# Row sums of the chosen tokens' softmax by TensorE products with ones, and value sets cleared by ScalarE

## The chip, the cores and the metric

The kernel runs on the eight cores of one Trainium2 chip. Cores 0 to 3 work on the first sequence of the batch and 4 to 7 on the second. No core waits for another: each gets the same data with the 128 model columns rotated so that its own 32 come first, computes nearly everything, and writes its 32 columns of the output. The time is device microseconds of the slowest core; lower is better.

## The reference

Input x is 2 sequences of 1024 tokens with 128 columns. Three layers follow one another, each behind a layer norm:

```python
x = x + 0.5 * ffn(layernorm(x))
x = x + attention(layernorm(x))     # 16 heads of 8 columns, rope, causal
x = x + 0.5 * ffn(layernorm(x))     # the same weights again
```

`ffn` is a routed transformer block. A router weighs every token; the 127 best of the 1024 are gathered, in the order of their places. On these alone:

```python
q, kk = rope(heads(hn @ wq)), rope(heads(hn @ wk))     # hn = rmsnorm(x_sel)
sc = einsum(q, kk) / sqrt(8) + mask_of_the_chosen
a = softmax(sc, axis=-1)
x1 = x_sel + einsum(a, heads(hn @ wv)) @ wo
x2 = x1 + gelu(rmsnorm(x1) @ w1) @ w2
```

and the result, times the token's weight, is put back at its place. The division by the softmax's row sum is what the first half of the change computes in another way.

## The kernel before

The program is written by hand, one instruction stream per engine, each with its own waits on semaphores. An engine runs its stream strictly in this order, so whatever stands behind a waiting instruction waits too. Every stream has the same stages: `ffn(0)`, the attention in the middle (from about 50 to 200 us), and `ffn(1)`.

**The start of `ffn(f)`.** VectorE compares the router weights of all tokens in pairs (`compare`, line 662), and TensorE sums the comparisons (`ranks`). VectorE adds both to each token's rank (`rcol`, line 680) and writes for each of eight blocks of tokens a 128x128 matrix that is 1 where token and rank meet (`slots_t`, line 682). TensorE multiplies these with the normalised tokens (`gather`); the product is the chosen tokens in `xs` (line 691). ScalarE takes them turned (`ht`, line 935), TensorE makes queries and keys, and ScalarE copies the turned keys (`kt`, line 938) and queries.

**The chosen softmax.** Scores come in four groups of four heads, one PSUM bank each. VectorE adds the mask and takes the negated row maximum (line 731). ScalarE takes the exponential of each head (line 956) and, through `accum_out`, its row sum into a column of `prob_sum`. TensorE turns the exponentials (`prob_turned`, line 1167), VectorE copies three groups of them to `pt` (`turned`, line 737) and ScalarE the last. In `outputs(q)` TensorE makes two things in one bank: four products of `prob_rec` (the inverted sums of line 744, each column broadcast to 32) with the identity, which lay the reciprocals out over 32 partitions per head (line 1175), and four products of values `vs` with `pt` (line 1182). In `normalise_chosen(q)` VectorE copies the former to SBUF (`o_rec`, line 749) and multiplies the latter by it (line 751). The order of VectorE's stream is what sets the pace here:

```python
for q in range(3):
    sums_inverted(q)
    turned(q)
    if q:
        normalise_chosen(q - 1)
sums_inverted(3)
normalise_chosen(2)
normalise_chosen(3)
```

TensorE then needs all four `ot` groups for x1 and its turned copy, and the rest of the layer follows one step at a time: second norm, w1, gelu, w2, and the rows put back.

**Values and their clears.** `vs` holds the chosen tokens' values, 8 columns of each 32, and `v_set` those of the attention in the middle, with a 1 in the ninth column; the rest must be zero. In `ffn(0)`'s time POOL clears both with memsets (lines 552 to 554), after it has made the rope angles. ScalarE writes values into `vs` at line 952 (it waits for `vs_clear`) and into `v_set` at line 1013 (`v_set_clear`), just before the attention's scores. In this time ScalarE loads the exponential's table by an `early_exp` (line 930) and then has nothing to do until `ht`.

## Time and profile before

| | |
|---|---|
| median of 3 runs | 239.96 us (239.89 to 240.45) |
| the profiled execution's own time | 240.51 us |
| its span, first to last instruction | 238.8 us on core 3 (236.2 to 238.8 over the cores) |
| busy on core 3 | TensorE 90%, VectorE 75%, ScalarE 54%, POOL 29% |
| chain that ended last, share of the span | TensorE 64%, VectorE 16%, ScalarE 7%, DMA 4% |
| granted TensorE clock, mean | 0.968 to 0.978 over the cores |

All times within a profile count from its span's start. The profiled execution took 1.7 us more than its longest span; that part lies before the first and after the last instruction. The chain is followed back from the last instruction, at each step to what released it, so its shares add up to the span. The granted clock is a share of TensorE's full 2.4 GHz, so that 0.50 is 1.2 GHz.

### The profile page before, as it was taken

To read this page: it belongs to the slowest core of one execution; us is meant where nothing else is said; L and a number is where in the kernel's file an instruction comes from. 1 tells how busy PE (TensorE), PEld (TensorE's weight loads), DVE (VectorE), ACT (ScalarE), POOL (GpSimd) and SP (SyncE) were. 2 spreads that over 40 slices of the span, in tenths; PEclk is the share of its full clock that TensorE was granted. 3 is DMA by queue.
4 is the path that set the end of the run, shared out by engine and by line. 5 is a ranking of instruction groups with operands and counts; after the bars stand their busy time and mean duration, and the time that the engine had idled before them with its cause. 6 is when DMAs were issued, how large, how long until landed. Compare 5 with 4: busy or idle time off the path is not lost.

```text
span 238.8 us, 5000 instructions; the slowest of 8 cores (236.2 to 238.8 us)
## 1 busy us (share of the span) xinstructions
PE 215.8 (90%) x1781; PEld 117.7 (49%) x1781; DVE 178.4 (75%) x599; ACT 128.3 (54%) x303; POOL 68.6 (29%) x135
## 2 busy tenths in 40 slices
PE   6576999898885999999999999999999999789995
PEld 2336967653342433424354344345445655377672
DVE  6898587464875899999979969878840188886943
ACT  3630278304450035817957858767879953205931
POOL 4884290022563104130023023014115451005000
PEclk9996799999997799999999999999999999999999
DMA  3992000000257432303101001000000000000000
GB/s 99 244 308 63 0 3 3 0 0 0 69 154 207 121 100 59 110 0 109 45 5 49 0 5 51 3 0 5 2 6 0 3 1 3 0 0 3 1 3 22
DMA packets 6774, 11.08 MB, mean 46 GB/s; under 512 B 2172, under 2 KB 4572, under 8 KB 6493
## 3 DMA queue, kind: packets, MB, share of 16 engines
q1 hardware_dynamic: 6749, 10.76, 15.1%
q8 instruction: 14, 0.23, 0.4%
q14 instruction: 11, 0.09, 0.1%
HBM read 8.86 MB, written 1.70 MB: 44 GB/s over the span
## 4 chain that ended last, share of the span: by engine, by line
PE 64%; DVE 16%; ACT 7%; DMA 4%; issue 4%; SPq 3%; POOL 2%; DVEq 0%
PE psum L1079 44%; PE psum L1395 14%; DVE parts_cmp L662 4%; ACT shared L956 4%; DVE hidden L868 3%; DMA rb<-in_rb 2%; DVE slots_t L682 2%; DMA k<-qk_parts 2%; PE psum L1167 1%; PE psum L1409 1%; DVE scr L647 1%; SPq L418 1%; POOL rstd L521 1%; SPq L397 1%; PE psum L1175 1%
## 5 line engine op out<-in xcount | busy, mean ns | idle before, releaser
L868 DVE CUSTOM_DVE_ANT_0 hidden<-psum,diagmask 128x128 bf16<-128x128 f32 (+7 forms) x128 | 89.0, 754 | 13.5 <-PE psum L1079 7.3
L1039 ACT ACTIVATE shared<-psum 128x512 f32<-128x512 f32 x108 | 56.8, 607 | 12.0 <-PE psum L1079 11.5
L1079 PE MATMUL psum<-k,q 72*128 72x512 bf16 (+1 forms) x192 | 51.6, 341 | 4.3 <-DMA k<-qk_parts 3.4
L1079 PE MATMUL psum<-q,k 75*128 75x512 bf16 (+2 forms) x192 | 46.7, 327 | 0.3 <-DVE rope_c L881 0.3
L1079 PE MATMUL psum<-ones 128*128 128x512 bf16 x121 | 36.3, 412 | 2.1 <-DVE ones L796 2.1
L1079 PEld LDWEIGHTS psum<-k,q 72*128 72x128 bf16 x192 | 15.6, 100 | 28.9 <-DVE mx L868 16.6
L1395 PE MATMUL psum<-shared,v 128*32 128x256 f32 (+1 forms) x480 | 28.6, 362 | 0.2 <-ACT rope_c L1056 0.2
L1079 PEld LDWEIGHTS psum<-q,k 75*128 75x128 bf16 x192 | 16.7, 97 | 19.8 <-ACT shared L1039 5.3
L593 POOL TENSOR_SCALAR_AFFINE_SELECT shared<-shared 128x512 f32<-128x512 f32 x24 | 14.9, 634 | 31.2 <-ACT shared L1039 30.2
L1039 ACT ACTIVATE parts_cmp<-psum 128x512 f32<-128x512 f32 x36 | 19.2, 602 | 2.8 <-PE psum L1079 2.6
L1395 PEld LDWEIGHTS psum<-shared,v 128*32 128x32 f32 x480 | 13.0, 109 | 11.7 <-issue 4.6
L1079 PEld LDWEIGHTS psum<-ones 128*128 128x128 bf16 x121 | 11.9, 105 | 12.6 <-issue 4.3
L604 POOL CAST max_of<-mx 128x16 bf16<-128x16 f32 x8 | 1.6, 196 | 48.4 <-DVE mx L868 41.5
L1050 ACT ACTIVATE shift<-psum 48x128 bf16<-48x128 f32 x8 | 2.1, 267 | 23.1 <-PE psum L1079 23.1
L662 DVE SCALAR_TENSOR_TENSOR parts_cmp<-psum,xn,later 128x512 bf16<-128x512 f32 (+7 forms) x16 | 12.0, 813 | 0.7 <-PE psum L1093 0.7
L956 ACT ACTIVATE shared<-shared,nmx 128x127 f32<-128x127 f32 x32 | 12.3, 386 | 0.1
L528 POOL TENSOR_TENSOR rs<-ms,neghalf 128x1 f32<-128x1 f32 x4 | 2.3, 564 | 32.0 <-DVE ms L668 32.0
L915 ACT ACTIVATE xn<-xa,nmr,rstd 128x128 f32<-128x128 f32 x16 | 6.5, 482 | 8.3 <-POOL nmr L523 8.3
L521 POOL TENSOR_TENSOR rstd<-veps,neghalf 128x4 f32<-128x4 f32 x6 | 6.2, 1038 | 16.2 <-DVE veps L641 16.2
L868 DVE DVE_READ_ACCUMULATOR2_ANT mx<- 128x1 f32 x128 | 10.7, 83 | 0.0
L1395 PE MATMUL psum<-parts_cmp,v 128*32 128x256 f32 (+1 forms) x160 | 10.3, 362 | 0.0
L1079 PE MATMUL psum<-xn,slots_t 128*128 128x141 f32 x32 | 6.3, 371 | 4.0 <-DVE slots_t L682 4.0
(202 smaller groups left out, 324.5 us busy)
## 6 DMA issues: line engine op xcount, KB each, us to landing
q<-qk_parts SPq DMA_DIRECT2D x24, 96.0 KB
k<-qk_parts SPq DMA_DIRECT2D x24, 96.0 KB
qk_parts<-parts_cmp SPq DMA_DIRECT2D x12, 128.0 KB, 2.4
masks<-in_masks SPq DMA_DIRECT2D x1, 1024.0 KB, 9.1
rope_c<-in_rope SPq DMA_DIRECT2D x1, 1024.0 KB
xa<-in_x SPq DMA_DIRECT2D x2, 256.0 KB, 3.0
fw<-in_fw SPq DMA_DIRECT2D x2, 256.0 KB, 6.4
fwo<-in_fwo SPq DMA_DIRECT2D x1, 256.0 KB, 5.5
```

The source lines that it names most:

```text
L397: sp.dma_start(q_set[HD * PARTS * a:HD * PARTS * (a + 1), g, h].rearrange("p j t -> p (j t)"), src.unsqueeze(1).to_broadcast([HD, PARTS, H ...
L418: sp.dma_start(qk_scr[which, h, :, :, p].rearrange("g d j t -> (g d) j t"), parts[:, which, p, cols]).then_inc(stored_parts[which][h][p], 16)
L521: P.tensor_tensor(half(rstd, h), half(veps, h), neghalf[:, 0:HB], ALU.pow).then_inc(rstd_ready, 1)
L593: last = P.affine_select(out=v, in_=v, compare_op=ALU.is_ge, fill=0.0, base=0, pattern=[[0, HG], [1, 128]], channel_multiplier=-1)
L662: V.scalar_tensor_tensor(cmp[:, CMP_AT[k]:CMP_AT[k + 1]], wrow[:, 128 * k:T], xn[:, k, AUX_W:AUX_W + 1], later[:, 0:T - 128 * k], ALU.is_l ...
L682: V.tensor_scalar(slots_t[:, k], iota_row[:], rcol[:, k:k + 1], None, ALU.is_equal).then_inc(slots_t_ready, 1)
L868: V.tensor_tensor_reduce(out=junk_v[:, x % 3, 0:n], in0=psum[:, first_bank:first_bank + (n + 511) // 512].rearrange("p a c -> p (a c)")[:, ...
L915: last = A.activation(xn[:, k, 0:D], x[:, k], ACT.Identity, bias=nmr[:, k:k + 1], scale=rstd[:, k:k + 1])
L956: last = A.activation(prob[:, h, 0:KEEP], sc[:, h, 0:KEEP], ACT.Exp, bias=nmx[:, h:h + 1], scale=-1.0, accum_out=prob_sum[:, h:h + 1])
L1039: A.activation(p_buf[e % CHUNKS_KEPT][:, n * m:n * m + n, 0:512 // n], bank(BANK_OF["st", e, m][0]).rearrange("p (j q) -> p j q", j=n), AC ...
L1079: return M.matmul(out, w, m, start=start, stop=stop)
L1395: last = M.matmul(psum[VW * j:VW * j + VW, OUTPUT_BANK, q:q + hi - lo], v_set[:, kb, HG * g + j], p_buf[e % CHUNKS_KEPT][:, j, lo:hi], sta ...
```

## The change

ScalarE's exponentials no longer give sums. TensorE makes them: for each head a product of ones (127 x 32) with the turned exponentials `pt`, written where the products of `prob_rec` went, so that every one of a head's 32 partitions holds the sums of its 128 queries. VectorE inverts them as it takes them out of PSUM: `V.reciprocal` over 128x128 in place of the copy. The small reciprocals, `prob_sum`, `prob_rec` and their semaphore are gone. `outputs(q)` waits for the turned copy before its first product. And the clears of `vs` and `v_set` are copies of ones with scale 0 on ScalarE, behind `early_exp`.

```diff
@@ POOL, ahead of ffn(0) @@
             P.memset(ones_row[:], 1.0)
 
-            P.memset(vs[:].rearrange("p h w -> p (h w)"), 0.0).then_inc(vs_clear, 1)
-            step(P.memset(v_set[:].rearrange("p n h w -> p (n h w)"), 0.0))
-            P.memset(v_set[:, :, :, HD].rearrange("p n h -> p (n h)"), 1.0).then_inc(v_set_clear, 1)
             ffn(0)
@@ VectorE @@
-                def sums_inverted(q):
-
-                    hs = slice(HG * q, HG * q + HG)
-                    ve.wait_ge(exp_ready, 5 * f + (q + 1 if q < 3 else 5))
-                    V.reciprocal(prob_rec[:, hs], prob_sum[:, hs]).then_inc(prob_rec_ready, 1)
-
                 def normalise_chosen(q):
 
                     ve.wait_ge(o_ps, G * f + q + 1)
-                    V.tensor_copy(o_rec[:, q], bank(OUTPUTS[q], 128, 256)).then_inc(o_rec_ready, 1)
+                    V.reciprocal(o_rec[:, q], bank(OUTPUTS[q], 128, 256)).then_inc(o_rec_ready, 1)
                     ve.wait_ge(o_rec_ready, G * f + q + 1)
                     V.tensor_tensor(ot[:, q], bank(OUTPUTS[q], 0, 128), o_rec[:, q], ALU.mult).then_inc(ot_ready, 1)
 
                 for q in range(3):
-                    sums_inverted(q)
                     turned(q)
                     if q:
                         normalise_chosen(q - 1)
-                sums_inverted(3)
                 normalise_chosen(2)
                 normalise_chosen(3)
@@ ScalarE, ffn(0) behind early_exp, and the exponentials @@
+                    A.activation(vs[:].rearrange("p h w -> p (h w)"), ones_set[:, 0:H * VW], ACT.Copy, scale=0.0).then_inc(vs_clear, 1)
+                    for k in range(0, NB, 2):
+                        A.activation(v_set[:, k:k + 2].rearrange("p n h w -> p (n h w)"), ones_set[:], ACT.Copy,
+                                     scale=0.0).then_inc(v_set_clear, 1)
+                    ac.wait_ge(v_set_clear, NB // 2)
+                    A.activation(v_set[:, :, :, HD].rearrange("p n h -> p (n h)"), ones_set[:, 0:NB * H], ACT.Copy).then_inc(v_set_clear, 1)
+
                 ac.wait_ge(ht_ps, f + 1)
...
-                    last = A.activation(prob[:, h, 0:KEEP], sc[:, h, 0:KEEP], ACT.Exp, bias=nmx[:, h:h + 1], scale=-1.0,
-                                        accum_out=prob_sum[:, h:h + 1])
+                    last = A.activation(prob[:, h, 0:KEEP], sc[:, h, 0:KEEP], ACT.Exp, bias=nmx[:, h:h + 1], scale=-1.0)
@@ TensorE @@
                 def outputs(q):
 
-                    pe.wait_ge(prob_rec_ready, G * f + q + 1)
-                    for j in range(HG):
-                        h = HG * q + j
-                        M.matmul(psum[VW * j:VW * j + VW, OUTPUTS[q], 128:256], prob_rec[:, h:h + 1].to_broadcast([128, VW]), ident[:],
-                                 start=True, stop=True)
                     if q < 3:
                         pe.wait_ge(pt_ready_v, 3 * f + q + 1)
                     else:
                         pe.wait_ge(pt_ready_a, 2 * (f + 1))
+                    for j in range(HG):
+                        M.matmul(psum[VW * j:VW * j + VW, OUTPUTS[q], 128:256], ones_row[0:KEEP, 0:VW], pt[0:KEEP, HG * q + j],
+                                 start=True, stop=True)
```

Behind ScalarE's early exponential, `ht` was the next in its stream. Before:

```order
L930 ACTIVATE early_exp<-red 128x1 [waits trig_ready]
L935 ACTIVATE ht<-psum,ln 128x128 [waits loaded_f,ht_ps]
L938 ACTIVATE kt<-psum 128x128 [waits kt_ps]
L940 ACTIVATE qt<-psum 128x128 [waits qt_ps]
L943 ACTIVATE shared<-kt,headmask 128x128 [waits kt_ready]
```

With the change six instructions stand between, the last of them behind a wait:

```order
L919 ACTIVATE early_exp<-red 128x1 [waits trig_ready]
L921 ACTIVATE vs<-ones 128x512
L923 ACTIVATE v<-ones 128x1024 x4
L926 ACTIVATE v<-ones 128x128 [waits v_set_clear]
L931 ACTIVATE ht<-psum,ln 128x128 [waits loaded_f,ht_ps]
L934 ACTIVATE kt<-psum 128x128 [waits kt_ps]
```

VectorE's stream from the first turned copy to the last product of a layer (`shared` is here `pt` at 127x512 and `o_rec` at 128x128, `umask` is `ot`), before:

```order
L744 RECIPROCAL prob_rec<-prob_sum 128x4 [waits exp_ready]
L749 COPY shared<-psum 128x128 [waits o_ps]
L751 TENSOR_TENSOR umask<-psum,shared 128x128 [waits o_rec_ready]
L749 COPY shared<-psum 128x128 [waits o_ps]
L751 TENSOR_TENSOR umask<-psum,shared 128x128 [waits o_rec_ready]
```

These five rows are its end; the whole of it is now:

```order
L734 COPY shared<-psum 127x512 [waits pt_ps] x2
L740 RECIPROCAL shared<-psum 128x128 [waits o_ps]
L742 TENSOR_TENSOR umask<-psum,shared 128x128 [waits o_rec_ready]
L734 COPY shared<-psum 127x512 [waits pt_ps]
L740 RECIPROCAL shared<-psum 128x128 [waits o_ps]
L742 TENSOR_TENSOR umask<-psum,shared 128x128 [waits o_rec_ready]
L740 RECIPROCAL shared<-psum 128x128 [waits o_ps]
L742 TENSOR_TENSOR umask<-psum,shared 128x128 [waits o_rec_ready]
L740 RECIPROCAL shared<-psum 128x128 [waits o_ps]
L742 TENSOR_TENSOR umask<-psum,shared 128x128 [waits o_rec_ready]
```

The four small reciprocals are gone, and a 128x128 reciprocal stands in each place of a 128x128 copy; the order is else the same.

## Rows read from the trace of the kernel before

**Rows 1.** Span and mean granted clock of three of the eight cores.
```profile
core 3: 238.8 us, clock 0.970
core 5: 238.4 us, clock 0.968
core 6: 236.2 us, clock 0.971
```

**Rows 2.** Core 3, timeline from 16.5: start us, us, engine, line, operation.
```profile
16.53 3.51 POOL L553 MEMSET v<- 128x4096 f32 x1
17.16 4.20 DVE L682 TENSOR_SCALAR slots_t<-iota_row,rcol 128x128 f32<-128x128 f32 x8
20.17 4.13 PE L1079 MATMUL psum<-xn,slots_t 128*128 128x141 f32 x16 [3.32 <-DVE slots_t L682]
```

**Rows 3.** Core 3, lines 680, 935, 938: ns min/median/max, first and last start.
```profile
L680 DVE TENSOR_TENSOR rcol<-psum,before_row x2: 166/166/167, 17.0 to 209.1; 128x8 f32<-128x8 f32 x2
L935 ACT ACTIVATE ht<-psum,ln x2: 368/368/368, 25.8 to 213.0; 128x128 f32<-128x128 f32 x2
L938 ACT ACTIVATE kt<-psum x2: 278/278/278, 28.7 to 215.9; 128x128 f32<-128x128 f32 x2
```

**Rows 4.** Core 3, window 22 to 23 us; after POOL comes the granted clock.
```profile
22.00:23.00 1.00, 1.00 (x6) 1.00 (x6) 0.79 (x2) 0.00 (x0) 0.00 (x0) 0.50 0.17 16
```

**Rows 5.** Core 6: VectorE's timeline, line 938, and window 12 to 13.
```profile
19.79 0.17 DVE L680 TENSOR_TENSOR rcol<-psum,before_row 128x8 f32<-128x8 f32 x1 [2.23 <-PE psum L1079]
L938 ACT ACTIVATE kt<-psum x2: 277/278/279, 26.6 to 213.4; 128x128 f32<-128x128 f32 x2
12.00:13.00 1.00, 1.00 (x7) 0.66 (x6) 1.00 (x7) 0.47 (x1) 0.74 (x4) 0.50 0.96 277
```

**Rows 6.** Core 5, lines 680 and 938, then line 682 of core 0.
```profile
L680 DVE TENSOR_TENSOR rcol<-psum,before_row x2: 167/167/167, 18.7 to 208.7; 128x8 f32<-128x8 f32 x2
L938 ACT ACTIVATE kt<-psum x2: 278/278/278, 28.5 to 215.5; 128x128 f32<-128x128 f32 x2
L682 DVE TENSOR_SCALAR slots_t<-iota_row,rcol x16: 267/282/2146, 17.7 to 208.5; 128x128 f32<-128x128 f32 x16
```

**Rows 7.** Core 3, timeline of the first chosen softmax, ScalarE and VectorE.
```profile
33.30 0.38 ACT L956 ACTIVATE shared<-shared,nmx 128x127 f32<-128x127 f32 x1
33.69 0.38 ACT L956 ACTIVATE shared<-shared,nmx 128x127 f32<-128x127 f32 x1
37.49 0.29 DVE L749 COPY shared<-psum 128x128 f32<-128x128 f32 x1
38.42 0.69 DVE L737 COPY shared<-psum 127x512 f32<-127x512 f32 x1 [0.23 <-PE psum L1167]
40.66 0.29 DVE L751 TENSOR_TENSOR umask<-psum,shared 128x128 f32<-128x128 f32 x1
40.87 0.28 DVE L749 COPY shared<-psum 128x128 f32<-128x128 f32 x1
41.19 0.29 DVE L751 TENSOR_TENSOR umask<-psum,shared 128x128 f32<-128x128 f32 x1
```

**Rows 8.** Core 3, both reciprocals, and line 881: ns min/median/max.
```profile
L744 DVE RECIPROCAL prob_rec<-prob_sum x8: 166/167/173, 35.9 to 226.7; 128x4 f32<-128x4 f32 x8
L879 DVE RECIPROCAL zrec<-psum x8: 247/255/258, 109.2 to 196.6; 128x16 f32<-128x16 f32 x8
L881 DVE TENSOR_TENSOR rope_c<-psum,zrec x8: 291/291/292, 109.5 to 196.9; 128x128 f32<-128x128 f32 x8
```

**Rows 9.** Core 3, ScalarE: early exponential (timeline), line 983, group of line 943.
```profile
16.43 0.20 ACT L930 ACTIVATE early_exp<-red 128x1 f32<-128x1 f32 x1
L983 ACT ACTIVATE diagmask<-ones x1: 1056/1056/1056, 2.1 to 2.1; 128x1024 bf16<-128x1024 bf16 x1
L943 ACT ACTIVATE shared<-kt,headmask 128x128 f32<-128x128 f32 x8 | 2.5, 396 | 0.0
```

**Rows 10.** Core 3, timeline: the gather of the second feed-forward layer.
```profile
209.63 2.20 PE L1079 MATMUL psum<-xn,slots_t 128*128 128x141 f32 x16 [0.65 <-DVE slots_t L682]
```

More of the change, by code:

```diff
@@ L253, in build @@
         ms, rs = (sb(n, [128, 2]) for n in ("ms", "rs"))
-        nmx, prob_sum, prob_rec = (sb(n, [128, H]) for n in ("nmx", "prob_sum", "prob_rec"))
+        nmx = sb("nmx", [128, H])
         umask = sb("umask", [128, MB, 128])
@@ L325, in build @@
         pt_ps, pt_ready_v, pt_ready_a = sem("pt_ps"), sem("pt_ready_v"), sem("pt_ready_a")
-        prob_rec_ready, o_ps, o_rec_ready, ot_ready = sem("prob_rec_ready"), sem("o_ps"), sem("o_rec_ready"), sem("ot_ready")
+        o_ps, o_rec_ready, ot_ready = sem("o_ps"), sem("o_rec_ready"), sem("ot_ready")
         x1_ps, x1_ready, x1t_ps, x1t_ready, rs_row_ps, hid_ps = sem("x1_ps"), sem("x1_ready"), sem("x1t_ps"), sem("x1t_ready"), sem("rs_row_ps"), sem("hid_ps")
@@ L1011, in values @@
                 ac.wait_ge(v_ps, h + 1)
-                ac.wait_ge(v_set_clear, 1)
+                ac.wait_ge(v_set_clear, NB // 2 + 1)
                 A.activation(half(v_set, h)[:, :, :, 0:HD].rearrange("p n h w -> p (n h) w"),
```

## The prediction

> **What bounds the kernel now.** I read the table of cores first. Eight cores run the same program on their own columns, and the time is the slowest one's: 238.8 us on core 3, 238.4 on core 5, but 236.2 on core 6 [rows 1]. The profiled execution took 240.51 us, so 1.71 us lie around its longest span, and it stands 0.55 us over the median of 239.96.
>
> Then the timeline of the start. POOL's memset of `v_set` fills 16.53 to 20.04. VectorE's eight `slots_t` comparisons begin at 17.16 and take 4.20 us, and TensorE's gather, which needs them, starts only at 20.17 after 3.32 us of idling [rows 2]. The chip then grants 0.50, the lower level of 1.2 GHz [rows 4], and the gather takes 4.13 us. The second layer does the same work with no memset beside it: gather 2.20 us [rows 10], and from the rank column (line 680) to the turned keys (line 938) 6.8 us, against 11.7 in the first layer [rows 3]. So the clear of a buffer that only the attention needs costs core 3 some 4.9 us here.
>
> Last I read the chosen softmax, which is the same in both layers. ScalarE starts an exponential every 0.39 us, and VectorE handles turned copies and pairs of copy and product that normalise a group of four heads; the last pair ends at 41.48 [rows 7]. x1 and everything behind it waits for that pair.
>
> **The change, part by part.**
>
> *Clears to ScalarE.* POOL has nothing else to do then, no DMA moves, so the comparisons run as in the second layer. ScalarE is free from 16.63 [rows 9]. It now issues one clear of 512 elements, four of 1024 and one write of 128 ones. 1024 take 1.06 us [rows 9] and 128 take 0.28 (line 938) [rows 3], so 512 take 0.65 by the line between them: 5.2 us end to end, less six overlaps of 0.1 (eight instructions of 396 ns fill 2.5 us [rows 9]), and a wait of the last for the four. The queue is free at about 21.3. Queued behind is `ht`, due 3.9 us after the rank column [rows 3], at 20.9: it is 0.4 us late, and the keys follow 2.9 us behind it, at 24.2 instead of 28.7. **Core 3 gains 4.5 us and comes to 234.3.**
>
> *But the slowest core changes.* On core 6 the rank column itself comes at 19.8, after a wait of 2.23 us for rank sums that TensorE ran at 0.50, and its keys at 26.6 [rows 5]. That is 6.8 us later, what the second layer takes anyway: the memset was nearly over when the comparisons began, so core 6 gains nothing and stays at 236.2. Core 5 has its rank column at 18.7 and will have its keys at 25.5 instead of 28.5 [rows 6], 235.4. The other five had a stall in the first comparison like core 0's 2.15 us [rows 6] (four of them a longer one, of about 3 us) and the slow gather behind it; without both they end under 234.5. **Term: 238.8 to 236.2, -2.6 us**, where core 3 alone would say -4.5.
>
> *Exponentials without sums.* A similar activation without accumulator repeats every 0.3 us [rows 9], not 0.39 [rows 7], so the last of 16 ends about 1.3 us earlier. Up to the second group TensorE is busy with scores and turned slots, so the first pair on VectorE still starts at 37.49. The gain counts only if VectorE isn't late after that.
>
> *Sums by ones.* The ones products have the shape and number of the value products they stand ahead of, and replace as many with `prob_rec`: nothing on TensorE. They now wait for the turned copy instead of a small reciprocal, and behind them TensorE's queue holds the value products, which waited for that copy already, and the next group's transposes, which the wait could hold up by the length of four small products.
>
> *The reciprocal.* Four small ones per layer (0.17 us each [rows 8]) go, two of them into waits. Instead each of four copies of 128x128 (0.28 us [rows 7]) becomes a reciprocal of 128x128. No row has one of this width. The low end is the copy's 0.28, if each element costs what a copy's does. The high end is the 16-element row scaled by width, 0.255 x 8 = 2.04 us. Between them the two reciprocal rows decide, as they are the same instruction: 167 ns for 4 elements, 255 for 16 [rows 8], 7.3 ns an element over a fixed 0.14. For 128: 0.255 + 112 x 0.0073 = **1.08 us**, 0.8 more than the copy.
>
> The Trainium skill (VectorE: DVE Perf Modes, "First, the fixed hardware budget") says that Reciprocal is an iterative divide with a repeat count of 8. At eight cycles of that page's 0.96 GHz an element, an estimate, it would take 1.19 us and the sum would end at 242.3.
>
> From 37.49 VectorE now has four pairs and one turned copy without a gap. A pair is the reciprocal, 0.04 to the product and 0.21 until the next may start; the turned copy adds 0.69 less 0.08 of overlap; the last product adds 0.08 [rows 7]. 37.49 + 4 x (1.08 + 0.25) + 0.61 + 0.08 = 43.50, against 41.48. **Term: +2.02 us a layer, +4.0 for two**, and all of the exponentials' gain is hidden under it. At 1.0 us a reciprocal it is +3.4, at 1.19 +4.9.
>
> **Sum.** 236.2 + 4.0 + 1.71 - 0.55 = **241.4 us**, 0.6% slower. A measurement of this kernel can tell about 0.3% from no change.
>
> **The rivals.**
>
> *C: a wide reciprocal costs what a copy does.* For it: the 16-element row reads every 32nd element of a PSUM bank, and the 4-element one reads SBUF in line, so the 88 ns between them may be the stride. Against it: the product of line 881 reads the same bank, in strided runs of eight, and takes 0.29 us for 128 elements, as one in line does [rows 7, 8]. Then VectorE waits for TensorE again and the earlier exponentials give about 0.9 us a layer of their 1.3: 236.2 - 1.8 + 1.16 = 235.6 us, faster by 1.8%. The sign turns at a reciprocal of 0.90 us, where 4 x (0.90 + 0.25) + 38.18 is 1.3 over 41.48, half of 2.6. Chance 0.20. The Trainium skill (Vector Engine (DVE) Microarchitecture Reference, section 3.2) says that the divide chain spans all eight slices of the pipe; if an element enters each cycle, this is the case, and no row here shows it.
>
> *A: no core is late on its own.* Core 6's late rank sums come from a clock that fell before them, and two of eight cores show it here. In executions where none does, core 3's 234.3 is the slowest: 234.3 + 4.0 + 1.16 = 239.5 us, within the noise. Chance 0.12.
>
> *B: the clock falls in the new gaps.* Between the last pairs TensorE has one product per 1.3 us; it idled 3.32 us before the low clock of rows 2 and 4. If it falls there in a slowest core, products cost (4.13 - 2.20) / 8 = 0.24 us more each [rows 2, 10], and some 12 of them lie on the path to the residual: 2.9 us, 244.3 us. For it: little work for 2.4 us. Against it: no single gap is half of that 3.32. Chance 0.15.
>
> *D: the change doesn't do what it says.* ScalarE's clears could run slower into f32 than line 983 does into bf16 and hold `ht` back by another microsecond or two. On core 6 that is hidden, so it would cost little. Chance 0.03.
>
> **How the numbers follow.** The forecast has 0.50, with its own range 240.4 to 242.7 (a reciprocal of 1.0 to 1.19 us, 0.4 for which core is last). Slower by over 0.3% (above 240.7): the forecast but for its low end of 0.08, B, and little of D: 0.56 with rounding. Faster (below 239.2): C and nearly half of A: 0.26. Within: the rest, 0.18. The range reaches down to C, since without it and B three in ten would be out, and up into B: 235.5 to 243.8.
>
> **What would show each step.** Comparisons of 0.28 us each at 17 us on core 3 and a granted clock of 1.00 from 20 to 26 show the first term; keys at about 26.6 on the core that ends last show that the slowest core changed. The reciprocal's mean at 1.08 us, with VectorE never waiting for TensorE between 37.5 and the last pair (shifted by the gain), shows the second; pairs that wait, and a mean near 0.3, show C. A granted clock of 0.5 behind the fourth pair shows B. I am wrong in size if the slowest core after the change has an early rank column, and wrong in sign if the reciprocal is under 0.90 us.

## The result and the profile after

The changed kernel takes 241.49 us (median of 20 runs), the kernel before 240.24 beside it on the same chip (20 runs). The ratio is 1.005, with a 95% interval of 1.003 to 1.007: slower by half a per cent. The profiled execution took 240.43 us, with 238.7 on its slowest core. The ratios, and the times and spans of the runs below, leave out each run in which one die ended over 1% later at a lower clock or that took over 1.5% more than the fastest of its kernel, so that e10 to e13 rest on two to nine runs each and on two to five of the kernel before.

**Cores.** From the table of cores of the changed kernel:

```profile
core 3: 237.4 us, clock 0.978
core 5: 236.3 us, clock 0.986
core 6: 238.7 us, clock 0.978
```

Core 3 fell from 238.8 and core 5 from 238.4; core 6 rose from 236.2 to 238.7 and now ends last [rows 1].

**Start of core 3.** Its timeline from the rank column on:

```profile
16.96 0.20 ACT L919 ACTIVATE early_exp<-red 128x1 f32<-128x1 f32 x1
17.15 1.66 DVE L679 TENSOR_SCALAR slots_t<-iota_row,rcol 128x128 f32<-128x128 f32 x8
17.49 2.20 PE L1074 MATMUL psum<-xn,slots_t 128*128 128x141 f32 x16 [0.65 <-DVE slots_t L679]
17.59 3.88 ACT L923 ACTIVATE v<-ones 128x1024 f32<-128x1024 bf16 x4
20.53 0.33 PE L1184 MATMUL psum<-ident,xs 128*128 128x128 f32 x1 [0.17 <-DVE xs L688]
21.50 0.42 ACT L926 ACTIVATE v<-ones 128x128 f32<-128x128 bf16 x1
21.73 0.34 ACT L931 ACTIVATE ht<-psum,ln 128x128 f32<-128x128 f32 x1
24.55 0.28 ACT L934 ACTIVATE kt<-psum 128x128 f32<-128x128 f32 x1 [2.49 <-PE psum L1192]
```

The comparisons take 1.66 us where they took 4.20, and the gather 2.20 where it took 4.13 [rows 2]. The keys come at 24.55 instead of 28.7 [rows 3]. The transpose behind `ht` is done at 20.86, yet `ht` starts at 21.73: ScalarE is at its clears.

ScalarE's exponentials of that core, busy us and mean ns of one:

```profile
L952 ACT ACTIVATE shared<-shared,nmx 128x127 f32<-128x127 f32 x32 | 9.5, 387 | 0.1
```

The 32 of two layers fill 9.5 us, so that one starts every 0.29 us, where it was 0.39 [rows 7].

**Start of core 6.** Its timeline, and the window from 12 to 13 us (the granted clock stands behind the five engines):

```profile
20.20 0.17 DVE L677 TENSOR_TENSOR rcol<-psum,before_row 128x8 f32<-128x8 f32 x1 [1.23 <-PE psum L1074]
26.98 0.28 ACT L934 ACTIVATE kt<-psum 128x128 f32<-128x128 f32 x1 [2.49 <-PE psum L1192]
12.00:13.00 1.00, 0.62 (x4) 0.22 (x3) 0.93 (x7) 0.50 (x1) 0.83 (x3) 0.50 1.01 296
```

The rank column is late by itself, and the keys follow it by 6.8 us, as they did before the change [rows 5]. So here the clears brought nothing. How late it is by what shows in TensorE's first transposes, on core 6 and then on core 5, which has the earliest rank column (16.38):

```profile
11.47 1.09 PE L1088 MATMUL psum<-ident,xn 128*128 128x128 f32 x4 [3.62 <-DVE xn L652]
...
8.66 0.62 PE L1088 MATMUL psum<-ident,xn 128*128 128x128 f32 x4 [0.25 <-DVE xn L652]
```

They come 2.8 us later on core 6, and from them to the rank column it takes 8.7 us instead of 7.7, with the clock at 0.50 from 9.9 to 16.7.

**Normalisation on core 6**, VectorE's timeline from the first pair to x1:

```profile
35.66 0.96 DVE L740 RECIPROCAL shared<-psum 128x128 f32<-128x128 f32 x1
36.65 0.29 DVE L742 TENSOR_TENSOR umask<-psum,shared 128x128 f32<-128x128 f32 x1
36.86 0.68 DVE L734 COPY shared<-psum 127x512 f32<-127x512 f32 x1
37.46 0.95 DVE L740 RECIPROCAL shared<-psum 128x128 f32<-128x128 f32 x1
...
38.65 0.95 DVE L740 RECIPROCAL shared<-psum 128x128 f32<-128x128 f32 x1
...
39.84 0.95 DVE L740 RECIPROCAL shared<-psum 128x128 f32<-128x128 f32 x1
40.82 0.29 DVE L742 TENSOR_TENSOR umask<-psum,shared 128x128 f32<-128x128 f32 x1
41.69 0.29 DVE L751 TENSOR_TENSOR x<-psum,xs 128x128 f32<-128x128 f32 x1 [0.58 <-PE psum L1074]
```

No row between the first pair and the last has an idle time in brackets: VectorE is the bound of this stretch. A pair repeats every 1.19 us. From the start of the first to the start of the last product it takes 5.16 us, against 3.70 before [rows 7]. TensorE waits in turn, 0.66 and 0.70 us ahead of the output products of the third and fourth groups.

**Behind those gaps**, TensorE's timeline of core 4 and one of its windows:

```profile
36.78 0.49 PE L1074 MATMUL psum<-fwo,umask 128*128 128x128 f32 x2 [0.66 <-DVE umask L742]
37.97 0.49 PE L1074 MATMUL psum<-fwo,umask 128*128 128x128 f32 x2 [0.70 <-DVE umask L742]
38.52 1.67 PE L1074 MATMUL psum<-umask,fwo 128*128 128x128 f32 x8
39.00:40.00 1.00, 1.00 (x7) 0.94 (x7) 0.47 (x4) 0.00 (x0) 0.56 (x1) 0.50 0.00 0
```

The eight products of `fwo` take 1.67 us here and 1.06 on core 6. The clock is at 0.50 from 38.8 to 42.2, and core 4 loses 1.0 us between x1 and `proc`. Core 3 shows the same in the second layer. Neither core ends last in this execution.

**Stage by stage.** Each number is the mean over the eight cores of one profiled execution, from the starts of four rows in each layer: rank column (`rcol`), keys (`kt`), x1 and `proc`. Of the runs described below, those that tell most stand beside the two kernels.

```
us                       rcol 1  rcol-kt  kt-x1  x1-proc  proc-rcol 2  rcol-kt  kt-x1  x1-proc  proc-end
before                    17.5    10.4    13.3     6.0      160.7        6.8    13.3     6.0      3.6
the change                17.6     7.1    14.7     6.2      160.3        6.8    14.7     6.1      3.6
e1 clears alone           17.3     7.1    13.3     6.0      160.4        6.8    13.3     6.0      3.7
e2 sums alone             19.2     8.4    14.7     6.0      160.6        6.8    14.7     6.0      3.7
e3 copy for reciprocal    18.2     7.0    12.9     6.0      160.6        6.8    12.9     6.0      3.7
e4 gaps filled            17.6     7.1    15.4     6.1      160.2        6.8    15.4     5.9      3.7
e5 cut reciprocals        17.1     7.3    15.2     6.7      160.3        6.8    15.1     6.6      3.7
e7 start warmed           18.0     6.8    13.3     6.0      160.0        6.8    13.3     6.0      3.6
e10 late clears           18.7     6.8    13.3     6.0      160.8        6.8    13.3     6.0      3.6
e12 router loads first    20.5     6.8    13.3     6.0      160.2        6.8    13.3     6.0      3.6
```

The change wins 3.3 us once, between rank column and keys, and loses 2.8 us in two pieces of 1.4, between keys and x1. The other big number, the 160 us of attention, does not move with it.

### The profile page after: what moved, and what is told of

Read it like the earlier page. It is cut to its first block, busy times and chain, and to the rows that moved or that the text cites. A ratio compares the mean times of both kernels' runs of the same rounds, so it can differ in the third digit from the quotient of the medians.

```text
span 238.7 us, 4955 instructions; the slowest of 8 cores (235.4 to 238.7 us)
## 1 busy us (share of the span) xinstructions
PE 213.6 (89%) x1773; PEld 115.3 (48%) x1781; DVE 179.8 (75%) x591; ACT 130.0 (54%) x277; POOL 64.6 (27%) x132
## 4 chain that ended last, share of the span: by engine, by line
PE 58%; DVE 16%; issue 11%; DMA 5%; POOL 4%; SPq 3%; ACT 3%; POOLq 0%; DVEq 0%
PE psum L1074 40%; PE psum L1388 14%; DMA rb<-in_rb 3%; DVE hidden L857 3%; DMA k<-qk_parts 2%; DVE parts_cmp L659 2%; DVE shared L740 1%; DVE slots_t L679 1%; PE psum L1402 1%; DVE scr L644 1%; SPq L418 1%; POOL rstd L521 1%; SPq L397 1%; DVE mx L857 1%; DVE slots_t L683 1%
## 5 line engine op out<-in xcount | busy, mean ns | idle before, releaser
L1074 PE MATMUL psum<-k,q 72*128 72x512 bf16 (+1 forms) x192 | 50.7, 333 | 4.4 <-DMA k<-qk_parts 3.2
L1074 PE MATMUL psum<-ones 128*128 128x512 bf16 x113 | 35.1, 424 | 2.4 <-DVE ones L785 2.1
L1074 PEld LDWEIGHTS psum<-k,q 72*128 72x128 bf16 x192 | 15.2, 98 | 29.7 <-DVE mx L857 17.8
L1074 PEld LDWEIGHTS psum<-q,k 75*128 75x128 bf16 x192 | 16.7, 97 | 19.8 <-ACT shared L1034 5.3
L1034 ACT ACTIVATE parts_cmp<-psum 128x512 f32<-128x512 f32 x36 | 19.2, 602 | 2.8 <-PE psum L1074 2.6
L952 ACT ACTIVATE shared<-shared,nmx 128x127 f32<-128x127 f32 x32 | 9.5, 387 | 0.1
L1074 PE MATMUL psum<-shared,wqk 128*128 128x512 f32 x16 | 7.4, 603 | 2.0 <-ACT shared L987 2.0
```

Of the source, the lines that this page charges most:

```text
L952: last = A.activation(prob[:, h, 0:KEEP], sc[:, h, 0:KEEP], ACT.Exp, bias=nmx[:, h:h + 1], scale=-1.0)
L1034: A.activation(p_buf[e % CHUNKS_KEPT][:, n * m:n * m + n, 0:512 // n], bank(BANK_OF["st", e, m][0]).rearrange("p (j q) -> p j q", j=n), AC ...
L1074: return M.matmul(out, w, m, start=start, stop=stop)
```

## The experiments

The theory: (1) the clears on ScalarE gain 2.9 us on a typical core, but less on the slowest, since that is a core with a late rank column; (2) the wide reciprocals cost it back. The rivals: the reciprocals cost little and something else grew (C); the low clock behind the gaps sets the slowest core (B); the typical core decides, late rank columns do not (A).

The time is the median. Spans are averaged here in two ways, over all eight cores and over the slowest core of each run, since the two part:

```
                          time, us   ratio to before [95%]     mean core   slowest core
before (with e1 to e4)     240.3                                 237.3        238.6
the change                 241.4     1.005  [1.003, 1.007]       237.4        239.7
e1 clears alone            238.3     0.990  [0.987, 0.994]       234.4        236.3
e2 sums alone              243.2     1.013  [1.010, 1.016]       240.2        241.6
e3 copy for reciprocal     238.2     0.989  [0.985, 0.993]       233.8        236.2
e4 gaps filled             242.2     1.007  [1.004, 1.010]       238.2        240.4
e6 start warmed, e1        237.6     0.988  [0.986, 0.991]       233.8        235.7
e7 e6, clears late         236.7     0.985  [0.983, 0.987]       233.6        234.9
e8 start warmed, change    240.1     0.999  [0.998, 1.001]       236.9        238.4
e10 late clears            239.1     0.993  [0.985, 1.001]       234.8        237.1
e11 22 products            237.2     0.985  [0.976, 0.994]       233.6        235.0
e12 router loads first     240.5     1.000  [0.995, 1.006]       236.5        239.1
e13 masks later            236.7     0.983  [0.977, 0.989]       233.5        235.0
```

### e1 and e2: the two halves

e1 moves the clears and leaves the softmax as it was. e2 is the softmax edit with the clears on POOL:

```diff
+            P.memset(vs[:].rearrange("p h w -> p (h w)"), 0.0).then_inc(vs_clear, 1)
+            step(P.memset(v_set[:].rearrange("p n h w -> p (n h w)"), 0.0))
+            P.memset(v_set[:, :, :, HD].rearrange("p n h -> p (n h)"), 1.0).then_inc(v_set_clear, 1)
...
-                ac.wait_ge(v_set_clear, NB // 2 + 1)
+                ac.wait_ge(v_set_clear, 1)
```

> The kernel before with its clears moved to ScalarE and nothing else. If a core's gain is the memset's stall and the slow gather behind it, and the slowest core is then one whose rank sums came late by themselves, as forecast (-2.6 us): 237.6 us, ratio 0.989. If late rank columns are rare and every core gains like core 3 did: 235.7 us, ratio 0.981. If the clears only push another wait into the same place (ht behind them): 239 us or more, ratio above 0.995.

> The change without its clears: sums by ones and wide reciprocals, POOL still clears. The profile after shows 0.95 us for a wide reciprocal and 1.4 us more per layer up to the last product. By that alone: +2.8 us, 243.0 us, ratio 1.012. If TensorE's clock falls in the new gaps on a slowest core in most executions: +4 to +5, ratio about 1.018. If the sums are free and the change's loss is in the clears: ratio 1.000.

The clears gain 1.0%, the sums lose 1.3%. On the mean core the halves are -2.9 and +2.9 us and add up to the change's +0.1. On the slowest core they do not: -2.3 and +3.0, but the change has +1.1. The reason is in e2's profile, VectorE's rank column and comparisons and TensorE's gather on core 3, then on core 6:

```profile
16.73 0.17 DVE L681 TENSOR_TENSOR rcol<-psum,before_row 128x8 f32<-128x8 f32 x1 [0.24 <-PE psum L1071]
16.93 4.20 DVE L683 TENSOR_SCALAR slots_t<-iota_row,rcol 128x128 f32<-128x128 f32 x8
19.94 2.91 PE L1071 MATMUL psum<-xn,slots_t 128*128 128x141 f32 x16 [3.31 <-DVE slots_t L683]
...
20.81 0.17 DVE L681 TENSOR_TENSOR rcol<-psum,before_row 128x8 f32<-128x8 f32 x1 [2.13 <-PE psum L1071]
21.01 1.66 DVE L683 TENSOR_SCALAR slots_t<-iota_row,rcol 128x128 f32<-128x128 f32 x8
21.35 2.20 PE L1071 MATMUL psum<-xn,slots_t 128*128 128x141 f32 x16 [0.65 <-DVE slots_t L683]
```

Core 6 has its rank column 4.1 us after core 3, and its gather 1.4 us after: while POOL's memset is at work, the early cores' comparisons take 4.20 us, and the late core's, when it is over, 1.66. So the memset holds back only the cores that are early. It pulled the cores together, so a late rank column cost little. With the memset gone the late core is late by all of it: the slowest is 2.3 us over the mean core in the change, 1.3 before.

### e3: a copy in the place of the wide reciprocal

The kernel is the change, and leaves out the inversion of the sums.

```diff
-                    V.reciprocal(o_rec[:, q], bank(OUTPUTS[q], 128, 256)).then_inc(o_rec_ready, 1)
+                    V.tensor_copy(o_rec[:, q], bank(OUTPUTS[q], 128, 256)).then_inc(o_rec_ready, 1)
```

> The change with the wide reciprocals back to copies; it leaves out the inversion of the sums. If the reciprocals' length (0.95 against 0.29 us) is what the softmax loses, the sums' stage becomes shorter than before by 0.9 us a layer, and together with the clears: 240.2 - 2.6 - 1.8 = 235.8 us, ratio 0.982. If the loss is in the ones products or in their later wait, it stays near the change's own 241.5, ratio 1.005.

It takes all of the softmax's loss back, and kt-x1 falls from 14.7 to 12.9. So the reciprocals are that loss, 1.8 us a layer against copies in the same places. What I expected beyond that was missing: it is no faster than e1 within the intervals, and only 0.44 us a layer shorter from keys to x1, half of the 0.9 that rival C counted on. VectorE on e3's core 3:

```profile
32.54 0.29 DVE L740 COPY shared<-psum 128x128 f32<-128x128 f32 x1
...
33.75 0.29 DVE L740 COPY shared<-psum 128x128 f32<-128x128 f32 x1
...
34.96 0.29 DVE L740 COPY shared<-psum 128x128 f32<-128x128 f32 x1 [0.60 <-PE psum L1175]
```

The first copy starts 8.69 us after the keys, e1's 8.77. The third waits 0.60 us for TensorE, as in e1 (0.61). So of the exponentials' 1.3 us less than 0.1 arrives at the first pair. Another 0.32 us is won between the first pair and the second (1.21 us apart, 1.53 in e1), where a small reciprocal and a wait of 0.23 us for the third turned copy stood. The last 0.04 us lies behind.

### e4: the gaps filled

```diff
                     last = mm(bank(3, 0, D), ot[:, q], fwo[:, q], start=(q == 0), stop=(q == G - 1))
+                    if q < G - 1:
+                        keep_warm(4, TURNED[3])
```

> The change with four warming products of 0.21 us in each gap between the last pairs, on TensorE, which idles there. If the clock that falls behind the gaps (core 4 at 39 us, core 3 at 227 us in the profile after) sets the slowest core in many executions: about 1 us less than the change, 240.4 us, ratio 1.000, with a narrower spread. If those falls are not on slowest cores, or the warming products don't prevent them: 241.5 us, ratio 1.005.

In its profile no core has the low clock behind the last pairs, and x1-proc is 6.04 and 5.95 us (6.17 and 6.08 in the change). But the products stand in the path: kt-x1 is 15.4, 0.7 more, and the kernel is no faster than the change. The core that ended last, at 242.0 us, had its rank column at 21.2. So B is real, and in this kernel the remedy costs more than it saves.

What B costs the change has to be read with the remedy's own price taken off: e4's slowest core averages 240.4 us, 239.0 without its 1.4 us in two layers, against 239.7 in the change. The spread of the runs makes this 0.7 uncertain by about 0.4 (one standard error). The mean clocks on record with each run point the same way. In 7 of the 20 runs of the change the slowest core has one of 0.958 to 0.964, and these runs average 242.4 us, the other 13 241.2. Among the runs that the table counts, no slowest core of the kernel before, e1, e3, e4 or e10 is under 0.968. The record has only each core's mean, not where the clock fell, and core 2 of e2's profile comes to 0.963 by a longer low stretch in the attention (69 to 83 us), so not every one of the seven need be B.

### e5: the price of a reciprocal by width

```diff
-                    V.reciprocal(o_rec[:, q], bank(OUTPUTS[q], 128, 256)).then_inc(o_rec_ready, 1)
+                    src = bank(OUTPUTS[q], 128, 256)
+                    if q == 3:
+                        step(V.tensor_copy(o_rec[:, q], src))
+                        src = o_rec[:, q]
+                    w = (64, 32, 16, 128)[q]
+                    for c in range(0, 128, w):
+                        last = V.reciprocal(o_rec[:, q, c:c + w], src[:, c:c + w])
+                    last.then_inc(o_rec_ready, 1)
```

> The change, with the reciprocals of the first three groups of heads cut into pieces of 64, 32 and 16 columns, and that of the fourth taken from SBUF after a copy. It measures the price by width. Theory 1: the price goes by width with 6.2 ns an element over a fixed part of about 0.15 us, from PSUM in line as from the strided bank of the row of 16: 64 columns take 0.55 us, 32 take 0.35, 16 take 0.25, and SBUF's 128 about 0.95 less the difference in access (0.05 to 0.1). Theory 2: the row of 16 was dear for its stride; then the pieces show 7.3 ns an element less the stride, 16 columns in line take 0.20 or under, and the fixed part is smaller.

From its core 3: the first piece of 64, of 32 and of 16 columns, the 128 from SBUF, a piece of 16 directly behind another, and the row of 16 with the stride (ns min/median/max of the one instruction):

```profile
L746 DVE RECIPROCAL shared<-psum x1: 554/554/554, 32.8 to 32.8; 128x64 f32<-128x64 f32 x1
L746 DVE RECIPROCAL shared<-psum x1: 347/347/347, 34.6 to 34.6; 128x32 f32<-128x32 f32 x1
L746 DVE RECIPROCAL shared<-psum x1: 247/247/247, 35.8 to 35.8; 128x16 f32<-128x16 f32 x1
L746 DVE RECIPROCAL shared<-shared x1: 953/953/953, 37.4 to 37.4; 128x128 f32<-128x128 f32 x1
L746 DVE RECIPROCAL shared<-psum x1: 195/195/195, 36.0 to 36.0; 128x16 f32<-128x16 f32 x1
L875 DVE RECIPROCAL zrec<-psum x1: 249/249/249, 105.8 to 105.8; 128x16 f32<-128x16 f32 x1
```

And the changed kernel's own, on core 6:

```profile
L740 DVE RECIPROCAL shared<-psum 128x128 f32<-128x128 f32 x8 | 7.6, 950 | 0.0
```

Behind an instruction of another kind, 16 elements take 247 ns, 32 take 347, 64 take 554 and 128 take 950: 6.3 ns an element over a fixed 0.15 us. PSUM and SBUF cost the same. The row of 16 that reads every 32nd element takes 249 ns behind a product, as much as 16 in line, so the stride costs nothing that shows here. A reciprocal directly behind another one is recorded 50 to 60 ns shorter (195 ns for 16), which a mean over a cut group mixes in. Theory 1 was right at each width, 0.55, 0.35, 0.25 and 0.95 us, and theory 2 was not.

The run showed more than it was made for. The last pair is longer here by the copy, and TensorE's gaps are 0.77 and 1.02 us instead of 0.66 and 0.70. TensorE on core 3, and a window behind the gaps:

```profile
37.22 0.49 PE L1081 MATMUL psum<-fwo,umask 128*128 128x128 f32 x2 [0.77 <-DVE umask L749]
38.73 0.49 PE L1081 MATMUL psum<-fwo,umask 128*128 128x128 f32 x2 [1.02 <-DVE umask L749]
40.00:41.00 1.00, 1.00 (x5) 0.79 (x5) 0.23 (x2) 0.33 (x1) 0.52 (x1) 0.50 0.00 0
```

The low clock follows in 10 of 16 cases (eight cores, two layers), where the change has 2 and e4 none, and x1-proc grows to 6.7 and 6.6, by 0.65 us a layer over e1. So gaps a little longer than the change's are enough to make the fall frequent.

### e6, e7, e8: what makes a rank column late

In the eight profiles with 16 warming products at the start (before, the change, e1 to e5, e10) TensorE idles behind them until VectorE has the router's weighted sums for the first weight rows. Of the 20 cores that idled over 2.2 us there, 17 had the clock at 0.50 between there and the rank column; of the 16 under 1.1 us, none; of the 28 between, 7. Rank columns came at 16.1 to 18.1 us on the 40 cores without it, at 17.8 to 19.2 on the 10 with 3.4 us of it, at 19.8 to 21.2 on the 14 with 6.8 us. e6 is e1 with one number changed, e8 is the change with the same:

```diff
-            keep_warm(16, 3)
+            keep_warm(28, 3)
             pe.wait_ge(ident_ready, 1)
```

e7 is e6 with the v_set clears behind the first layer's Tanh:

```diff
                     A.activation(vs[:].rearrange("p h w -> p (h w)"), ones_set[:, 0:H * VW], ACT.Copy, scale=0.0).then_inc(vs_clear, 1)
-                    for k in range(0, NB, 2):
...
             A.activation(diagmask[:], ones_set[:], ACT.Copy, scale=0.0).then_inc(diagmask_clear, 1)
             ffn(0)
+            for k in range(0, NB, 2):
...
```

> The clears alone on ScalarE (as in e1), and 28 warming products instead of 16 ahead of the first weight rows, so that TensorE does not idle from about 7.4 to 10.4 us while it waits for the tokens. Theory: the slowest core is the one whose TensorE clock fell at 9 to 17 us for 6.8 us (rank column at 20 to 21 us instead of 16.4 to 17.5), and that fall follows this idle stretch. Then no core has its rank column after 18 us, the spread of the cores shrinks to about 1.5 us, the slowest core's span is about 234.6 and the time about 236.2 us (ratio to before 0.983), 2 us under e1's 238.3. Rival 1: the fall comes from something else, such as all cores starting together; then the rank columns still come as late as 20 to 21 us on some core and the time stays at 238.3 (0.991). Rival 2: the twelve products (0.22 us each, 2.6 us) end after the tokens have landed on the early cores and hold the weight rows up; then all cores get later by up to 1 us.

> As e6, but the five ScalarE instructions on v_set stand behind the first layer's Tanh, where ScalarE idles 6.6 us and nothing needs v_set yet; only the clear of vs stays ahead of ht. Theory: on a core with an early rank column (16.4 us) the five held ht back by 0.4 to 1.1 us in e1, from rank column to keys 7.8 us instead of 6.8; now every core takes 6.8. About 0.7 us less than e6 on the slowest core if its column is early: 235.5 us (0.980). Rival: they now delay the first tokens' normalisation of the attention or the slowest core is one with a late column, where nothing was held back: no less than e6, 236.2.

> The change with 28 warming products at the start instead of 16. Theory: without the early fall the change is the slowest core's 236.8 us that the undisturbed cores show in its profile, so about 238.4 us (ratio to before 0.992), 3 us under the change itself (241.5) and 2.2 over e6, and what is left between e8 and e6 is twice the 1.35 us of the reciprocals less nothing for the earlier exponentials: 2.7 at most. Rival: low clock behind the gaps between the last pairs (rival B of the prediction) sets the slowest core: then e8 stays near 240 us or above and the cores that end last show 0.50 behind 38 or 226 us.

e6 gained less than expected, 0.7 us on e1 with overlapping intervals of the ratio: early cores start their weight rows later (rival 2), and a core with late sums still idles. e8 is clearer: 1.3 us off the change's slowest core, 0.5 off its mean core, and the time is that of the kernel before. Expected was 238.4 us, so the warming is worth half of what I gave it; the last core of its profile, at 239.7, had its first weight rows at 12.83 us and the rank column at 21.4. Its x1-proc is 6.0, so B had no part in that one. With e13, whose ratio can't be told from its own, e7 is the fastest kernel of this case, **1.5% under the kernel before and some 2% under the change**. With 28 products a late core is rarer, not gone: core 6 ended at 239.5 us in a run of e6 that took 241.22, and core 4 at 238.8 in one of e7 that took 240.48. The table has neither; with them the ratios would be 0.991 and 0.988. rcol-kt is 6.8 on every core of e7, but so it is on every core of e6, whose earliest rank column comes at 17.55, so the 0.3 us between their mean cores is not shown to be the clears'.

### e10 and e11: the two edits of e7 apart

e10 is e7 with 16 warming products again, e11 with 22.

> The clears alone, those of v_set behind the first layer's Tanh as in e7, with the 16 warming products of the kernel before. It splits e7's gain (ratio 0.985) between its two edits. Theory: the place of the clears is worth something only on cores with an early rank column, whose keys come up to 1.0 us sooner than in e1; the slowest core has a late column (tokens landed late, clock at 0.50), so the time stays near e1's 238.3 us (ratio 0.990) and the mean core gains about 0.5. Rival: the place of the clears made e7's gain; then 0.985 here too, 236.7 us.

> As e10 with 22 warming products instead of 16 (28 in e7). In the profiles so far the weight rows start between 8.4 and 13.1 us, as the tokens land, 28 products end at 9.6 to 11.2 us, and no core on which TensorE idled less than 1.1 us ahead of its weight rows had a clock at 0.50 behind them, while 9 of the 11 that idled over 2.2 us with 16 products had one. Theory: 22 products end near 9.5 us, so early cores lose at most 1.0 us instead of 1.8 and the cores up to an arrival at 11 us keep their clock: the mean core is 0.3 to 0.5 under e7's 233.6 and the time the same as e7's or less, 236.5 us (0.985 or under). Rival: what matters is the one core whose tokens land after 11 us, and it idles over 1.5 us here and has its low clock back: 238 us, as e10.

The keys of an early core gain what was expected of the clears' new place: 6.8 us behind a rank column at 16.4 (core 4), where e1's core 2 takes 7.6 behind one at 16.3. The mean core did not gain the 0.5 expected of e10. But four cores of its profile have 6.8 us of low clock at 10 to 18 us, and they are the slow ones:

```profile
core 0: 236.9 us, clock 0.969
core 3: 237.5 us, clock 0.969
...
core 6: 237.3 us, clock 0.971
core 7: 237.6 us, clock 0.968
```

Its other four take 232.6 to 233.8 us. TensorE at the start of core 7, in e10 and then in e7:

```profile
12.30 1.09 PE L1098 MATMUL psum<-ident,xn 128*128 128x128 f32 x4 [3.96 <-DVE xn L652]
```

```profile
11.15 0.62 PE L1098 MATMUL psum<-ident,xn 128*128 128x128 f32 x4 [0.79 <-DVE xn L652]
```

After 3.96 us of idling the four transposes take 1.09 us, after 0.79 they take 0.62. So e7's gain looks to be the warming more than the place of the clears, though the intervals of the two ratios overlap a little. Between 22 and 28 products this measurement doesn't decide. The count in e11's expectation was short: it is 17 of 20, as above.

### e12 and e13: what makes the first sums late

The expectations above say that the tokens land late. That is wrong: in e10 the two halves land 3.0 to 3.8 us after their issue on every core, in the mean of the two. VectorE's first router product on e10's core 7, and two loads of that core (KB each, us from issue to landing):

```profile
10.51 0.35 DVE L644 SCALAR_TENSOR_TENSOR scr<-xa,mv,rw 128x128 f32<-128x128 f32 x1 [3.47 <-DMA rb<-in_rb]
```

```profile
xa<-in_x SPq DMA_DIRECT2D x2, 256.0 KB, 3.3
...
rb<-in_rb SPq DMA_DIRECT2D x1, 0.5 KB, 8.3
```

The half KB of rb, spread over 128 partitions, takes 8.3 us here and 4.3 on core 4, which has the earliest product. In the change it is 7.4 us on core 6, the last one, and 4.1 to 6.3 on the others. e12 is e7 with the router's loads first, e13 is e7 with the masks behind fqkv:

```diff
+            load(loaded_r, (rb[:], rb_d.partition_broadcast(128)), (rw[:], rw_d.partition_broadcast(128)))
             for h in (1, 0):
                 load(loaded_x[h], (half(xa, h), half(x_d, h)))
-            load(loaded_r, (rw[:], rw_d.partition_broadcast(128)), (rb[:], rb_d.partition_broadcast(128)))
```

> e7, with the loads of the router's weights issued first on SP's queue (rb at about 0.8 us instead of 2.2, then rw, then the two halves of the tokens, 0.9 us later than now). In the profiles of e7 and e10 the tokens land 3 us after their issue on every core, but the 0.5 KB of rb take 4.1 to 8.3 us from issue, and VectorE's first router product waits for rb by up to 3.5 us on the cores with a late rank column (7.1 us on e7's slowest core, 8.3 on e10's). Theory: the landing of rb is what makes a rank column late and, by TensorE's idling ahead of the weight rows, what brings the low clock. Then no core's router product starts after 8.5 us, rank columns lie between 17 and 18 us, and the slowest core comes down from 234.9 to about 234.0: 236.0 us, ratio 0.982. Rival 1: rb's landing depends on what all cores' queues hold at 5 to 9 us and not on its issue time: late cores as before, 0.985. Rival 2: the tokens 0.9 us later cost every core as much: 237.5, 0.988.

```diff
-            load(loaded_m, (masks[:], masks_d))
-            load(loaded_f, (ln1[:], ln1_d), (ln2[:], ln2_d), (fqkv[:], fqkv_d), (fwo[:], fwo_d), (fw1[:], fw1_d), (fw2[:], fw2_d))
+            load(loaded_f, (ln1[:], ln1_d), (ln2[:], ln2_d), (fqkv[:], fqkv_d))
+            load(loaded_m, (masks[:], masks_d))
+            load(loaded_f, (fwo[:], fwo_d), (fw1[:], fw1_d), (fw2[:], fw2_d))
```

> e7, with the 1 MB load of the masks issued behind fqkv (at about 7 us) instead of ahead of it (3.6 us). Theory: rb lands late because the masks' packets of all cores fill the 16 DMA engines while its own are in flight; with them behind, rb lands within 5.5 us of its issue on every core, no rank column is later than 18 us and the slowest core comes to about 234.0: 236.0 us, ratio 0.982. The masks take 7 to 12 us to land and are needed first at about 19.7 us, so they are just in time. Rival 1: they come too late, and the slots' products wait for them by 1 to 3 us on some core: 238 us or more, 0.99. Rival 2: the engines are filled by fqkv and the other weights just as well, and nothing changes: 0.985.

e12's loads on core 0:

```profile
xa<-in_x SPq DMA_DIRECT2D x2, 256.0 KB, 4.9
...
rb<-in_rb SPq DMA_DIRECT2D x1, 0.5 KB, 2.4
```

rb lands 2.4 to 2.6 us after its issue on seven cores, so its lateness is a matter of what stands ahead of it and beside it. But the tokens, issued 0.9 us later, also take 4.8 to 6.0 us instead of 3.6 at most in e7, and on one core 9.0. The rank column comes at 20.5 us on average against 18.0, and the mean core's span is 3.0 us longer than e7's: rival 2, at three times its price. So what the start loses comes out at the end in full. In e13 rb still took 8.3 us on core 2, whose rank column came at 20.8. But the edit did less than expected: the masks were issued at 5.1 us instead of 3.6, not at 7, and were in flight while rb was, which landed at 6.7 to 10.5 us. So the masks are neither shown to delay it nor cleared. The ratio cannot be told from e7's. What delays rb on one or two cores of an execution stays open.

## Why the prediction was right, and where it was not

The forecast was 241.4 us, 0.6% slower; the result is 241.49 and 0.5%. The mechanism held: the clears gain on the slowest core less than core 3 alone would say, and the wide reciprocals cost more than that. That the number fits to 0.1 us is luck, since three parts of the sum were off and cancel: the reciprocals by -1.3 us in two layers, the time around the span by +0.6, and some 0.6 us on the slowest core that the sum did not have.

- **Clears, core 3: right, size 0.4 off.** Gain 4.2 us to the keys instead of 4.5. `ht` is held 0.9 us, not 0.4: the early exponential starts at 16.96, not at 16.43. The clear of 512 takes 0.61 us; the line between the rows gives 0.61 too, not 0.65.
- **The slowest core changes: right; its cause only half.** The prediction put it on a clock that fell early. On core 6 of the change that is 1.0 us of the delay; 2.8 us come from its first sums, for which VectorE waits on a late load (rb, see e12), and the clock falls while TensorE idles 3.62 us for them. Core 6, with a rank column at 20.2 and keys 6.8 us behind it, ends last. e1's slowest core averages 236.3 us against 236.2 forecast. Rival A, which left this out, counted 234.3: one of e1's six runs is such a case, with no late core and 234.4 on the slowest.
- **Exponentials without sums: right.** An exponential starts every 0.29 us, and the first pair comes 8.7 us after the keys instead of 8.8 [rows 7]. Rival C wanted 0.9 us a layer of the 1.3; e3 shows 0.44 with a copy in the reciprocal's place.
- **Ones products: free, right.** In e3 they stand where the `prob_rec` products stood, and the stretch is shorter.
- **The reciprocal: the term that was mis-sized.** 0.95 us, not 1.08, so +1.37 us a layer (14.71 against 13.34), not +2.02. The forecast's own formula gives +1.50 with 0.95. The 7.3 ns an element came from 88 ns between rows of 4 and 16 elements [rows 8], where 12 elements at the 6.3 ns of e5 are 75. Some 8 of the 13 ns too many are in the row of 16, whose 255 is over the 247 that it takes behind another instruction; the stride that rival C suspected is not among them. Over 112 more elements 13 ns in 12 become 0.12 us. The Trainium skill (VectorE: DVE Perf Modes, "First, the fixed hardware budget") has a repeat count of 8 for Reciprocal, from which the prediction estimated 8.3 ns an element and 1.19 us at that page's clock; the runs show 6.3 ns and 0.95 us, and the measurement decides.
- **Rival C: excluded.** The reciprocal's 950 ns exclude a copy's price, and e3 shows what such a price would have given. The Trainium skill (Vector Engine (DVE) Microarchitecture Reference, section 3.2) has the divide chain span all eight slices, which the prediction named as this rival if an element enters each cycle; at 950 ns for 128 elements that is not so.
- **Around the span.** I set the profiled execution's 0.55 us over the median against the sum. The slowest core of before averages 238.6 us at a median of 240.3, so 1.7 us lie around it, not 1.16.
- **Rival B: there, at a third of its price.** Low clock in 2 of 16 cases of the profile, 1.0 us each where the prediction had 2.9, on cores that do not end last there. It was set aside since no gap would be half of 3.32 us; gaps of 0.66 and 0.70 were enough. Over the runs it seems to reach the slowest core in about a third of them (e4). The sum had no term for it.

The books on the slowest core: 236.3 (e1) + 2.8 (two layers) = 239.1, and the change averages 239.7. The 0.6 left is about what filling the gaps takes away (e4), so it is likely the low clock behind them. It is not shown, as the slowest cores of five runs of e1 and nine of e4 are few beside 18 of the change.

## What to carry to other kernels

A price taken from two narrow rows carries their small differences many times over: take both rows behind the same kind of instruction, or measure the width itself. Work that replaces small instructions by one on whole tiles can cost more than the accumulators that it spares. Before a stall that most cores share is removed, look at which cores it does not touch: they set the new end, and bound the gain. And a clear that nobody needs for long belongs where its engine sleeps, not where it is first free: here that was worth 0.8 us to the keys of the earliest cores, though not to a time that these runs can tell.

## What the runs showed of the hardware

- VectorE's Reciprocal in f32: 247, 347, 554 and 950 ns for 16, 32, 64 and 128 elements, that is 0.15 us and 6.3 ns an element, from PSUM or SBUF. Reading every 32nd element costs the same (249 ns for 16). Directly behind another reciprocal one is recorded 50 to 60 ns shorter; two of 64 take 0.97 us together, about as much as one of 128, eight of 16 take 1.03.
- ScalarE's exponential of 127 elements takes the same 387 ns with and without accumulator; without, the next one starts 0.29 us later instead of 0.39.
- Gaps of 0.66 and 0.70 us on TensorE were followed by the 1.2 GHz level in 2 of 16 cases, gaps of 0.77 and 1.02 in 10 of 16, and the same gaps filled with products in none of 16.
